# Strassen's seven quarter products in the down projection of three of four batches, in a fused attention and feed-forward kernel

### What is the reference?

```python
xn = _layernorm(x, axis=-1)
# attention, one head of 128 columns: s
qkv = xn @ Wqkv + bqkv
out = softmax(q @ k.T * scale) @ v
s = out @ Wo + bo
# feed-forward part, FF = 1792, weights -1, 0 or 1 times a scale per output: g
gate_out = xn @ gate_w.T
up_out = xn @ up_w.T
hidden = silu(gate_out) * up_out
g = silu(hidden @ down_w.T)          # the down projection: 512 x 1792 times 1792 x 512 per batch
return x + s * g
```

### Which lines change?

In batches 1 to 3 the down projection is a product of matrices cut in quarters: hidden (two halves of the rows by even and odd chunks) times the weights (even and odd chunks by two halves of the columns). It is made by Strassen's scheme, in Winograd's form, with seven products of quarters in place of eight. Each product is 28 matmuls of 256 columns (7 chunk pairs, 2 row tiles, the high and the low half). The four sums of quarters of hidden are made by VectorE after each odd chunk, their high halves by ScalarE, their low ones by GpSimd; the sums of the weights are made once, by GpSimd, during batch 1. The products are combined by VectorE from PSUM in eight operations, and the output of a batch is finished in five parts: three of 256 rows by 256 columns and two of 128 rows by 256 columns. Batch 0 keeps the form of before. The rows of x have one buffer in place of two; the sums of hidden live in the output buffer, the partial combinations in the buffers of the probabilities, and other small tiles are shared to make room. The scale of hidden is 2^-19 in place of 2^-17. The order of a few operations of batch 0 is moved.

```diff
-HID_SCALE = 2.0**-17
+HID_SCALE = 2.0**-19
...
+    QUARTERS = [(0, 0, 2, 0), (1, 0, 2, 0), (1, 0, 2, 1), (0, 0, 1, 1), (0, 1, 2, 1)]
+    QC = len(QUARTERS)
+    DOWN_PARTS = 8
+    WEIGHT_SUMS_AT = (1, 2, 3, 4, 5, 9, 10, 11)
+    COMBINES = 8
...
+        hid_hi = sb("hid_hi", [P, KP, 7, HS], F16)
+        hid_lo = sb("hid_lo", [P, KP, 7, HS], F16)
         gate_w = sb("gate_w", [P, HC, FF], F16)
         up_w = sb("up_w", [P, HC, FF], F16)
         down_w = sb("down_w", [P, FC, H], F16)
+        down_k = down_w[:].rearrange("p (k e) h -> p k e h", e=2)
+        b11, b21, b22 = down_k[:, :, 0, 0:HH], down_k[:, :, 1, 0:HH], down_k[:, :, 1, HH:H]
+        b12 = t3 = down_k[:, :, 0, HH:H]
+        tw = sb("tw", [P, 3, KP, HH], F16)
+        t1, t2, t4 = tw[:, 0], tw[:, 1], tw[:, 2]
...
+        x_rows = sb("x_rows", [P, TT, H], F32)
+        x_sb = lambda b: x_rows
         x_out = sb("x_out", [P, TT, H], F32)
+        sums = lambda k: x_out[:, 2 * ((k + 1) % 2):2 * ((k + 1) % 2) + 2, :].rearrange(
+            "p t (n s) -> p (t n) s", s=HS)
...
+        u2, u3, u4, quarter = aux
...
             def load_x_out(b):
                 for t in range(TT):
                     if b >= 1:
-                        sp.wait_ge(out_stored[t], b * STORES[t])
+                        sp.wait_ge(out_stored[t // 2], stores_before(t // 2, b))
+                        sp.wait_ge(sum_lo_made, 2 * (pairs_before(b) + (KP if t >= HT else KP - 1)))
                     sp.dma_start(x_out[:, t, :], x_tiles[b, t]).then_inc(xout_loaded[t], 16)
...
+            def take_sums_lo(b, k):
+                for n, (slots, rows) in enumerate(((slice(1, 2), slice(0, 1)), (slice(4, 7), slice(1, 4)))):
+                    pool.wait_ge(sum_hi_made, 2 * (pairs_before(b) + k) + (n + 1))
+                    nc.gpsimd.tensor_tensor(hid_lo[:, k, slots, :], sums(k)[:, rows, :], hid_hi[:, k, slots, :],
+                                            ALU.subtract).then_inc(sum_lo_made, 1)
+            def take_weight_sums(n):
+                ks = (slice(0, 4), slice(4, KP))[n % 2]
+                if n == 0:
+                    pool.wait_ge(down_loaded, 16 * B)
+                    pool.wait_ge(down_full, PC)
+                if n >= 4:
+                    pool.wait_ge(tw_made, n - 3 if n < 6 else n - 1)
+                out_w, left, right = ((t1, b12, b11), (t3, b22, b12), (t2, b22, t1), (t4, t2, b21))[n // 2]
+                nc.gpsimd.tensor_tensor(out_w[:, ks, :], left[:, ks, :], right[:, ks, :],
+                                        ALU.subtract).then_inc(tw_made, 1)
...
+            def take_sums_hi(b, k):
+                done = 4 * (pairs_before(b) + k)
+                for slots, rows, made in ((slice(1, 2), slice(0, 1), 1), (slice(4, 7), slice(1, 4), 4)):
+                    act.wait_ge(sum_made, done + made)
+                    nc.scalar.activation(hid_hi[:, k, slots, :], sums(k)[:, rows, :], ACT.Copy).then_inc(sum_hi_made, 1)
...
+                act.wait_ge(down_full, downs_before(b) + 1)
+                nc.scalar.activation(u2, part_bank(0), ACT.Copy).then_inc(first_copied, 1)
...
+            def take_sums(b, k):
+                done = 4 * (pairs_before(b) + k)
+                first, second, third, fourth = [sums(k)[:, n, :] for n in range(4)]
+                even, odd = hidden[:, 0, :], hidden[:, 1, :]
+                dve.wait_ge(hidden_made, b * FC + 2 * k + 2)
+                if k >= 2:
+                    dve.wait_ge(sum_lo_made, 2 * (pairs_before(b) + k - 1))
+                else:
+                    dve.wait_ge(out_stored[(k + 1) % 2], stores_before((k + 1) % 2, b))
+                nc.vector.tensor_tensor(first, even[:, HS:S], odd[:, HS:S], ALU.add).then_inc(sum_made, 1)
+                nc.vector.tensor_tensor(third, even[:, 0:HS], even[:, HS:S], ALU.subtract).then_inc(sum_made, 1)
+                dve.wait_ge(sum_made, done + 1)
+                nc.vector.tensor_tensor(second, first, even[:, 0:HS], ALU.subtract).then_inc(sum_made, 1)
+                dve.wait_ge(sum_made, done + 3)
+                nc.vector.tensor_tensor(fourth, odd[:, 0:HS], second, ALU.subtract).then_inc(sum_made, 1)
+            def combine(b, n, out_q, left, part, bank, op, after=0):
+                dve.wait_ge(down_full, downs_before(b) + part)
+                dve.wait_ge(combined, (b - 1) * COMBINES + after)
+                nc.vector.tensor_tensor(out_q, left, bank, op).then_inc(combined, 1)
+            def finish_quarter(b, n):
+                h, first, last, cols = QUARTERS[n]
+                done, size, tiles = pieces_before(b), (last - first) * HH, slice(2 * h + first, 2 * h + last)
+                part = lambda tile: tile[:, n % 2, 0:size].rearrange("p (t c) -> p t c", c=HH)
+                scale = half_down_s[:, bass.ts(cols, HH)].unsqueeze(1).broadcast_to([P, last - first, HH])
+                dve.wait_ge(combined, (b - 1) * COMBINES + (1, 4, 6, 7, 8)[n])
+                if n >= 2:
+                    dve.wait_ge(mixed_made, done + (n - 1))
+                nc.vector.tensor_tensor(part(half_y), quarter[:, 0:size].rearrange("p (t c) -> p t c", c=HH), scale,
+                                        ALU.mult).then_inc(halfy_made, 1)
+                dve.wait_ge(halfy_made, done + (n + 1))
+                if h == 0:
+                    dve.wait_ge(attn_made, (b + 1) * HT)
+                else:
+                    dve.wait_ge(attn_done, (b + 1) * HT)
+                nc.vector.tensor_tensor(part(half_mix), part(half_y), attn[:, tiles, bass.ts(cols, HH)],
+                                        ALU.mult).then_inc(halfmix_made, 1)
+                dve.wait_ge(ytanh_made, done + (n + 1))
+                dve.wait_ge(halfmix_made, done + (n + 1))
+                nc.vector.scalar_tensor_tensor(out=part(mixed), in0=part(y_tanh), scalar=1.0, in1=part(half_mix),
+                                               op0=ALU.add, op1=ALU.mult).then_inc(mixed_made, 1)
+                dve.wait_ge(mixed_made, done + (n + 1))
+                for t in range(2 * h + first, 2 * h + last):
+                    dve.wait_ge(xout_loaded[t], (b + 1) * 16)
+                nc.vector.tensor_tensor(x_out[:, tiles, bass.ts(cols, HH)], part(mixed),
+                                        x_out[:, tiles, bass.ts(cols, HH)], ALU.add).then_inc(out_made, 1)
+            def finish_group(b):
+                dve.wait_ge(first_copied, b)
+                combine(b, 1, quarter, u2, 2, part_bank(1), ALU.add)
+                finish_quarter(b, 0)
+                combine(b, 2, u2, u2, 3, part_bank(2), ALU.add)
+                combine(b, 3, u3, u2, 4, part_bank(3), ALU.add, after=2)
+                combine(b, 4, quarter, u3, 5, part_bank(4), ALU.subtract, after=3)
+                finish_quarter(b, 1)
+                combine(b, 5, u4, u2, 6, part_bank(5), ALU.add)
+                combine(b, 6, quarter, u3, 6, part_bank(5), ALU.add)
+                finish_quarter(b, 2)
+                combine(b, 7, quarter[:, 0:HH], u4[:, 0:HH], 7, part_bank(6)[:, 0:HH], ALU.add, after=5)
+                finish_quarter(b, 3)
+                combine(b, 8, quarter[:, 0:HH], u4[:, HH:H], 8, part_bank(7)[:, HH:H], ALU.add, after=5)
+                finish_quarter(b, 4)
...
+                take_sums(b, 0)
                 for c in range(2, FC):
                     gate_chunk(b, c)
+                    if c % 2 == 1:
+                        take_sums(b, c // 2)
...
             def scores(b):
...
+                    pe.wait_ge(halfy_made, pieces_before(b))
+                    if b >= 2:
+                        pe.wait_ge(combined, (b - 1) * COMBINES)
...
+            def down_group(b):
+                if b + 1 < B:
+                    pe.wait_ge(q_read, b + 2)
+                    pe.wait_ge(k_read, b + 2)
+                    pe.wait_ge(v_read, b + 2)
+                pe.wait_ge(attn_read, HT * (b + 1))
+                pe.wait_ge(attn_done, HT * (b + 1))
+                for n, (slot, w) in enumerate(((0, b11), (2, b21), (4, t2), (5, t3), (3, t4), (1, t1), (6, b22))):
+                    if n == 2 and b == 1:
+                        pe.wait_ge(tw_made, 8)
+                    if n == 4:
+                        pe.wait_ge(first_copied, b)
+                    if n >= 5:
+                        pe.wait_ge(combined, (b - 1) * COMBINES + n - 4)
+                    for t in range(2):
+                        bank = part_bank(n + 1 if n == 6 and t == 1 else n)
+                        if n == 6 and t == 1:
+                            pe.wait_ge(combined, (b - 1) * COMBINES + 3)
+                        for k in range(KP):
+                            if t == 0 and n < 2:
+                                pe.wait_ge(lo_made, b * FC + 2 * k + n + 1)
+                            if t == 0 and n == 2:
+                                pe.wait_ge(sum_lo_made, 2 * (pairs_before(b) + k + 1))
+                            for half in (hid_hi, hid_lo):
```

(94 more changed lines are left out.)

115 lines of the change are left out of this document (57 added, 58 removed).

### What does the profiler show before the change?

How to read it: one execution, slowest core, us unless ns; L and a number is a source line. 1 busy time by engine, 2 the same in 40 slices (tenths; PEclk the granted TensorE clock), 3 DMA queues, 4 the chain that set the end, 5 groups by cost and what they waited for, 6 DMA issues and landing times.

```text
span 371.7 us, 5420 instructions
## 1 busy us (share of the span) xinstructions
PE 364.8 (98%) x2092; PEld 189.4 (51%) x2092; DVE 217.8 (59%) x455; ACT 137.8 (37%) x241; POOL 119.3 (32%) x113
## 2 busy tenths in 40 slices
PE   7999999999999999999999999999999999999996
PEld 7644464464474444644456444464447444444445
DVE  6679875856666654367647755233256665443336
ACT  2662655325115543243312744233211554334101
POOL 5067348637101234433600134433200123433100
PEclk9999999999999999999999999999999999999999
DMA  7999558950014444000013543000001450000011
GB/s 165 296 303 198 78 103 102 152 52 2 28 72 135 93 102 139 0 3 0 5 54 118 98 101 82 2 1 2 0 28 72 134 93 14 2 0 1 2 56 56
DMA packets 54585, 27.36 MB, mean 74 GB/s; under 512 B 39328, under 2 KB 48544, under 8 KB 54560
## 3 DMA queue, kind: packets, MB, share of 16 engines
q1 hardware_dynamic: 39504, 21.51, 22.2%
q0 software_dynamic: 14624, 5.51, 13.2%
q10 hardware_dynamic: 432, 0.02, 0.1%
HBM read 20.99 MB, written 4.19 MB: 68 GB/s over the span
## 4 chain that ended last, share of the span: by engine, by line
PE 86%; DVE 7%; DMA 2%; ACT 2%; issue 1%; POOL 0%; SPq 0%; DVEq 0%; ACTq 0%
PE psum L946 49%; PE psum L1068 26%; PE psum L963 4%; PE psum L968 2%; DMA up_w<-in_up_t 2%; DVE gate_act L723 1%; PE psum L1036 1%; PE psum L1033 1%; PE psum L1034 1%; DVE hidden L729 1%; DMA x_both<-in_x 1%; DVE x_both L669 1%; DVE qkv_hi L680 1%; PE psum L1017 1%; PE psum L1022 1%
## 5 line engine op out<-in xcount | busy, mean ns | idle before, releaser
L346 POOL TENSOR_TENSOR hid_lo<-hidden,hid_hi 128x512 f16<-128x512 f32 x56 | 65.1, 1163 | 209.3 <-ACT hid_hi L452 209.3
L1068 PE MATMUL psum<-down_w,hid_hi 128*128 128x512 f16 (+2 forms) x336 | 88.8, 308 | 0.0
L1068 PE MATMUL psum<-down_w,hid_lo 128*128 128x512 f16 (+2 forms) x336 | 88.4, 308 | 0.0
L946 PE MATMUL psum<-xn_hi,up_w 128*128 128x512 f16 x220 | 83.4, 379 | 0.0
L946 PE MATMUL psum<-xn_lo,up_w 128*128 128x512 f16 x220 | 83.4, 379 | 0.0
L946 PE MATMUL psum<-xn_lo,gate_w 128*128 128x512 f16 x220 | 83.4, 379 | 0.0
L946 PE MATMUL psum<-xn_hi,gate_w 128*128 128x512 f16 x220 | 83.4, 379 | 0.0
L452 ACT ACTIVATE hid_hi<-hidden 128x512 f16<-128x512 f32 x56 | 35.2, 629 | 96.2 <-DVE hidden L729 96.2
L723 DVE SCALAR_TENSOR_TENSOR gate_act<-gate_act,psum 128x512 f32<-128x512 f32 x56 | 38.3, 685 | 52.2 <-ACT gate_act L447 52.2
L729 DVE SCALAR_TENSOR_TENSOR hidden<-gate_act,hid_scale,psum 128x512 f32<-128x512 f32 x56 | 41.9, 747 | 10.7 <-PE psum L946 9.3
L447 ACT ACTIVATE gate_act<-psum,tanh_scale 128x512 f32<-128x512 f32 x56 | 38.1, 680 | 23.7 <-PE psum L946 22.0
(11 more groups left out here) (128 smaller groups left out, 398.2 us busy)
## 6 DMA issues: line engine op xcount, KB each, us to landing
x_both<-in_x SPq DMA_DIRECT2D x16, 256.0 KB, 6.3
x_out<-in_x SPq DMA_DIRECT2D x16, 256.0 KB, 3.7
out<-x_out SPq DMA_DIRECT2D x12, 256.0 KB, 2.0
gate_w<-in_gate_t POOLq DMA_DIRECT2D x7, 256.0 KB, 9.0
up_w<-in_up_t POOLq DMA_DIRECT2D x7, 256.0 KB, 11.2
down_w<-in_down_t POOLq DMA_DIRECT2D x4, 448.0 KB, 9.3
wqkv_sb<-in_wqkv SPq DMA_DIRECT2D x2, 384.0 KB, 6.6
out<-x_out SPq DMA_DIRECT2D x4, 128.0 KB, 1.7
```

The costliest lines, as they stand in the source:

```text
L346: nc.gpsimd.tensor_tensor(hid_lo[:, c, :], hidden[:, c % 2, :], hid_hi[:, c, :], ALU.subtract).then_inc(lo_made, 1)
L946: last = nc.tensor.matmul(out, stationary, moving, start=(n == 0), stop=(n == len(terms) - 1))
L1068: last = nc.tensor.matmul(down_bank(n, lo, hi), half[:, c, bass.ts(t, P)], down_w[:, c, lo:hi], start=(c == 0 and half is hid_hi), stop=(c ...
```

### What were the times without the change?

| | before |
|---|---|
| device time, median of 3 | 373.8 us (373.49 to 373.81) |
| the profiled execution, its own time | 373.55 us |
| its span in the profile | 371.7 us |
| TensorE busy | 364.8 us, 98% |
| VectorE busy | 217.8 us, 59% |
| ScalarE busy | 137.8 us, 37% |
| GpSimd busy | 119.3 us, 32% |
| chain that ended last | TensorE 86%, VectorE 7%, DMA 2%, ScalarE 2% |
| granted TensorE clock | full speed in every slice of the span |

### What was predicted before the run?

TensorE was taken to bound the kernel: 373.8 - 6.1 (products of batches 1 and 2) + 1.4 + 4.7 + 4.7 (waits) + 1.7 (end) = 380.2, lowered to 379.6 us for absorbed delay; range 374.5 to 383.5.

### Did it help?

New time over old: 1.0767, so slower.

| | before | after |
|---|---|---|
| device time, median | 373.6 us (373.5 to 373.8) | 402.7 us (401.1 to 403.1) |
| the profiled execution, its own time | 373.55 us | 403.14 us |
| its span | 371.7 us | 401.3 us |

The change makes the kernel slower by 29.1 us: ratio 1.0767, 95% interval 1.0748 to 1.0785. The forecast was 379.6 us with a range of 374.5 to 383.5 us; the direction held, the size did not.

The account below looks back on a forecast made before the run.

Parts of the forecast that it names:

- the late finish: Batch end: VectorE ends 6.1 us after TensorE, before 1.4; chunk 0's hidden then comes 3.2 us later against TensorE.
- The saving: Down projections of three batches: seven products for eight leave 21.3 of 24.33 us, giving back 3.0 us each, 9.1 in all.
- The longer finish: End of the last batch: VectorE ends 27.4 us after the down projection began, for 25.7 before, 1.7 us longer.
- the first two products at 6.1 us: Finish of a batch: the first product pair is there 6.1 us after the down projection began.
- 16.7 us of VectorE's work: Finish of a batch: six wide and two half combinations, three wide and two half output parts, about 16.7 us together.
- the tanh and the gaps: Finish of a batch: these were said to add little to VectorE's time; no separate size given.
- The place without slack: Chunk 4's start in batches 2 and 3: late VectorE stops TensorE about 4.7 us each, including 1.4 before the scores.
- the first pair's sums: Batches 2 and 3: VectorE's sums after the first chunk pair, 1.7 us, stand ahead of chunk 2's gate read.
- Later sums fit between the chunks, GpSimd's too: After the first chunk pair: further sums, including GpSimd's, cause no more waiting; no time added.
- a wait of 1.4 us: Batch 1, after the old finish: TensorE stops for 1.4 us.
- The strongest way to the other side: Chunk 4's delay mostly absorbed, about 1 us a batch lost, time near 371.5 us; faster by over 0.2% got 0.14.
- the 0.6 us that the forecast took off for such waits: Some delay may be absorbed where VectorE waits for ScalarE, so the sum of 380.2 became 379.6 us.

### Why was the prediction wrong?

**The main cause.** The change is 29.1 us slower, and 26.2 us of that come from the sums of quarters of hidden, which are put on VectorE, between the chunks, where TensorE depended on VectorE without slack. With these sums left out on all engines, and all else of the change in place (the same 196 matmuls per down projection, the combinations, the weight sums), the kernel took 376.5 us for 402.7. They cost in three ways that build on each other: VectorE reads the gate banks late; GpSimd's operations hold these sums up; and TensorE's clock falls to half after the waits that follow. The run takes out the shares of VectorE, ScalarE and GpSimd in these sums at once; that VectorE's is the one that counts is read from the trace, where TensorE starts chunk 4 of each of the three batches as VectorE's gate read ends. Of the other 2.9 us of the 29.1, the late finish of a batch explains 1.6: with the sums left out, TensorE still waited 2.9 us in each of batches 2 and 3 and the end came 1.9 us later, against 6.1 us saved in the products of batches 1 and 2. The remaining 1.3 us stay open.

**The saving, right.** Seven products for eight were to take 3.0 us off each down projection. After the change those of batches 2 and 3 take 21.4 us, for 24.3 before.

**The longer finish, right in size, with a term missing.** The end was to come 27.4 us after the last down projection began, 1.7 us later than before. It came after 27.65 us, where it had been 25.7: eight combinations and five parts keep VectorE busy for 6 us after TensorE's last matmul. But the terms that the prediction named, the first two products at 6.1 us and 16.7 us of VectorE's work, make only 22.8 us, and the tanh and the gaps, said to add little, do not fill the rest. In the trace of the change most of it is VectorE waiting for later products, 1.8 and 2.4 us:

```profile
383.84 0.69 DVE L874 TENSOR_TENSOR probs_hi<-probs_hi,psum 128x512 f32<-128x512 f32 x1 [1.79 <-PE psum L1262]
386.89 0.69 DVE L874 TENSOR_TENSOR probs_lo<-probs_hi,psum 128x512 f32<-128x512 f32 x1 [2.37 <-PE psum L1262]
```

From the second of these, when the fifth product was ready, VectorE works almost without a gap to the end at 399.22 us.

**The place without slack, right for batches 2 and 3.** The prediction put 4.7 us of waiting in each, from the late finish and the first pair's sums ahead of the gate read that lets chunk 4 start. Measured are 1.4 us before the scores and 3.3 us at chunk 4, 4.7 us. The two parts were told apart by leaving the sums out: 2.9 us remain, the late finish, and 1.8 us are the sums.

**"Later sums fit between the chunks, GpSimd's too": the step that failed first.** The prediction gave batch 1 a wait of 1.4 us. It had 3.5 + 2.8 + 5.1 = 11.4 us. The sums were priced at 0.42 us each, by operations of 256 columns that had run with GpSimd idle, and GpSimd's new work was given no effect on VectorE. In the trace of the change the four sums of a pair in batch 1 look like this, beside the operation of GpSimd in the second fence:

```profile
126.45 2.34 DVE L863 TENSOR_TENSOR x_out<-hidden 128x256 f32<-128x256 f32 x1
128.72 0.41 DVE L864 TENSOR_TENSOR x_out<-hidden 128x256 f32<-128x256 f32 x1
...
182.11 1.03 DVE L863 TENSOR_TENSOR x_out<-hidden 128x256 f32<-128x256 f32 x1
183.07 1.38 DVE L864 TENSOR_TENSOR x_out<-hidden 128x256 f32<-128x256 f32 x1
184.37 1.85 DVE L866 TENSOR_TENSOR x_out<-x_out,hidden 128x256 f32<-128x256 f32 x1
186.26 0.78 DVE L868 TENSOR_TENSOR x_out<-hidden,x_out 128x256 f32<-128x256 f32 x1
```

```profile
125.85 2.66 POOL L418 TENSOR_TENSOR tw<-down_w 128x1024 f16<-128x1024 f16 x1
```

The 28 sums of batch 1 take 27.8 us of VectorE and those of batches 2 and 3 17.2 us each, for 11.8 us at 0.42 us apiece. Even without weight sums the fourth sum of a pair takes 1.26 us, since GpSimd by then splits off the low half of the odd chunk's hidden values. With all eight weight sums moved away from these sums the kernel took 390.8 us, 11.9 us less, and the wait at chunk 4 of batch 1 was 1.5 us, close to the 1.4 us of the prediction. What stayed besides in batch 1 was a wait of 3.2 us in its down projection. It comes, as far as a comparison of batches tells, from the sums beside the layer norm of a later batch in chunks 9 to 11: batch 2, without that, has no such wait, but no run moves the layer norm. The prediction had looked only at the start of a batch.

The Trainium skill, "SBUF — State Buffer", section "Who interferes with whom", says of this that a VectorE instruction with two SBUF inputs contends with a GpSimd instruction that reads SBUF, and one with at most one SBUF input outside the two-port modes does not. The trace agrees: 2.34 us for a sum of two SBUF tiles, and 0.66 to 0.69 us for the gate read, which has one input in PSUM, in every batch.

**The clock, left out altogether.** The prediction took TensorE's clock as full, as it was in every slice before. After waits of 2.8 us and more it fell to 1.2 GHz in five stretches of 3.4 or 6.8 us, and by the ratio of the two levels the matmuls in them took 11.7 us more than at 2.4 GHz. That it is the waits which do it was shown by filling them with matmuls that nobody reads: with 102 matmuls more the clock stayed full and the kernel took 396.2 us, 6.5 us less. The rest of the 11.7 us turns into waiting, because VectorE sets the pace of batch 1.

The Trainium skill, "TensorE: Matmul & The Clock Gate", section "What's actually happening", has the same two levels and the lower one after idling; the trace agrees, with 0.50 or 0.51 of full in the five windows and 1.00 else.

**The strongest way to the other side** was a delay absorbed by VectorE's waits for ScalarE, with a time near 371.5 us. It was not absorbed: the wait at chunk 4 came in each batch in full, and so the 0.6 us that the forecast took off for such waits was not there either.

**The rest of the change was rightly ignored.** With plain products in the new layout of buffers and the new order of batch 0 the kernel took 373.9 us, 1.0009 of before with an interval of 0.9993 to 1.0024.

### What carries over to other kernels?

Work saved on the bounding engine is worth its price only if what it needs from the others fits at the place where they are latest, in their program order: here 9 us of matmuls were bought with 84 short VectorE operations between reads that had no slack. Where a page shows an engine busy at 59%, look for the one row in which the bounding engine already waits for it, even for 0.2 us, and price every insertion in front of that row at the speed it has beside the other engines' new work, not alone. And count a wait of TensorE of some 3 us or more with the half clock that may follow it: the five waits of 2.8 us and more, 18.0 us together, brought 11.7 us of slower matmuls with them. Last, ask what the scheme gives when its dearest part is free: here, with the sums of hidden left out, it was still 2.9 us slower than the kernel before.

### What was not expected of the hardware?

- A VectorE sum of two SBUF tiles of 256 columns took 0.42 us with GpSimd idle and 2.34 us when it began 0.6 us into a GpSimd operation of 2.66 us: it ended 0.3 us after that operation. Three more sums of the same batch, of 1.16, 1.37 and 2.34 us, also ended 0.3 us after an operation of GpSimd, so they look held until it ends and not slowed. Very small ones are held too: with all weight sums moved, a step of the layer norm on 4 columns took 1.63 us for 0.15, beside GpSimd's low half of a pair's sums.
- The gate read and the hidden product, with one input in PSUM, kept 0.68 and 0.75 us beside the same GpSimd operations.
- In the kernel of the change, waits of 3.3 us at the same place in batches 2 and 3 brought 6.8 us of half clock in one and 3.4 us in the other; in the run with all weight sums moved the same wait brought none in batch 2 and 3.4 us in batch 3. A wait of 2.8 us once brought 3.4 us. Waits of 1.8 us and less brought none in any run.
